# First expert blocks of a two-layer vision transformer worked on inside the last two steps of its front

## What was changed

Blocks 0 to 4 of layer 0 leave the block stage and are placed, part by part, between the parts of the front's steps 14 and 15 on every engine (new `last_steps`). They use PSUM banks 0 and 1, which the embedding has left, for transposes, and for hidden and result. The first table is made one step earlier (step 12), so that loads can begin earlier. The ring is laid out by halves: slots 0 to 3 lie in the patch buffers of the even groups, free first, slots 4 to 7 in those of the odd ones, and SyncE waits for each half by itself. GpSimd issues the results of blocks 0 and 1 ahead of the rows of group 14 and those of 2 and 3 ahead of group 15. ScalarE's 12 pads are written in one piece ahead of its remaining blocks. The block stage begins at block 5. In `last_steps`, e is group 14 and f is group 15. The calls come in the order TensorE, ScalarE, VectorE, GpSimd.

```diff
-        wblk_of = {l.name: [part(xflat[u % 2][u // 2 % 2], 128, u // 4 * l.parts * l.W, l.parts * l.W) for u in range(NB)]
-                   for l in (L0, L1)}
-        xblk = [part(xflat[u % 2][2], 128, u // 2 * 2 * ROW, 2 * ROW).rearrange("p (q w) -> p q w", q=2)
+        wblk_of = {l.name: [part(*slot, l.parts * l.W) for slot in of]
+                   for l, of in ((L0, [(xflat[u // 4][u % 2], 128, u // 2 % 2 * L0.parts * L0.W) for u in range(NB)]),
+                                 (L1, [(xflat[u % 2][u // 2 % 2], 128, u // 4 * L1.W) for u in range(NB)]))}
+        xblk = [part(xflat[u // 4][2], 128, u % 4 * 2 * ROW, 2 * ROW).rearrange("p (q w) -> p q w", q=2)
                 for u in range(NB)]
-        yblk = [part(xflat[u % 2][2], 128, 8 * ROW + u // 2 * 2 * D, 2 * D).rearrange("p (q d) -> p q d", q=2)
+        yblk = [part(xflat[u // 4][2], 128, 8 * ROW + u % 4 * 2 * D, 2 * D).rearrange("p (q d) -> p q d", q=2)
                 for u in range(NB)]
...
+        AMID = 5
+
         def banks(l, i):
 
+            if l is L0 and i < AMID:
+                return 0, 1, 1
             if l is L0 and i >= ALONE:
                 return 0, 1, 2
             return i % 2, 2 + 2 * (i % 2), 6 + i % 2
+
+        def y_of(l, i):
+
+            at = l.block if l is L0 and i < AMID else 0
+            return ps[:, banks(l, i)[2], at:at + l.Q * D]
...
             for i in range(l.early):
+                if l is L0 and i % 4 == 0:
+                    for c in range(CHUNKS):
+                        sp.wait_ge(chunk_used[i // 4][c], GROUPS // 2)
                 for part_ in range(l.parts):
                     load_part(sp, l, i, 0, part_)
...
-            for h in range(2):
-                for c in range(CHUNKS):
-                    sp.wait_ge(chunk_used[h][c], GROUPS // 2)
             sp_blocks(sp, L0, among)
...
                 def alone(i):
-                    return l is L0 and i > ALONE
-
...
+                def t1(i):
+                    b = i % l.unroll
+                    pe.wait_ge(k.blk_in[b], k.in0[b] + 32 * l.parts * (i // l.unroll + 1))
                     if alone(i):
                         pe.wait_ge(k.xT_ready, k.i0 + i)
+                    if l is L0 and i == AMID:
+                        pe.wait_ge(k.y_ready, k.i0 + i)
...
+                def t2(i):
+                    b, p2 = i % l.unroll, i % 2
                     pe.wait_ge(k.xT_ready, k.i0 + i + 1)
                     if alone(i):
                         pe.wait_ge(k.h_ready, k.i0 + i)
+                        if i < AMID:
+                            pe.wait_ge(k.y_ready, k.i0 + i)
...
-                        o = ps[:, banks(l, i)[2], q * D:(q + 1) * D]
+                        o = y_of(l, i)[:, q * D:(q + 1) * D]
                         for f in range(l.FC):
...
+            t1, t2, t3 = block_parts(L0)
+
+            def expert_blocks(l, behind=None, begin=0):
+                t1, t2, t3 = block_parts(l)
+                t1(begin)
+                t1(begin + 1)
+                t2(begin)
+                for i in range(begin, l.blocks):
+                    if i + 2 < l.blocks:
+                        t1(i + 2)
+                    if i + 1 < l.blocks:
+                        t2(i + 1)
+                    t3(i)
                     if behind:
-                        behind(U * j + u)
...
-            FIRST_AT = GROUPS - 3
+                        behind(i)
+
+            FIRST_AT = GROUPS - 4
...
+                if g == FIRST_AT + 1:
+                    pe.wait_ge(T.tables_ready, 1)
...
-                tiles(11, KT)
                 if g == FIRST_AT:
                     first_table(L0)
+                tiles(11, KT)
...
+            def last_steps(g):
+                e, f = (g, 0, g // 2), (g + 1, 1, g // 2)
+                b1(*e)
+                a1(*f)
+                t1(0)
+                b2(*e)
+                t2(0)
+                t3(0)
+                a2(*f)
+                a3(*f)
+                t1(1)
+                r1(L0, *e)
+                t2(1)
+                a4(*f)
+                t3(1)
+                r2(L0, *e)
+                t1(2)
+                r3(L0, *e)
+                t2(2)
+                b1(*f)
+                t3(2)
+                t1(3)
+                b2(*f)
+                t2(3)
+                r1(L0, *f)
+                t3(3)
+                t1(4)
+                r2(L0, *f)
+                t2(4)
+                r3(L0, *f)
+                t3(4)
...
-            j = GROUPS // 2 - 1
-            step(2 * j, 0, j, True, False)
-            step(2 * j + 1, 1, j, False, False)
+            last_steps(GROUPS - 2)
             tables(L0)
...
-            expert_blocks(L0, among)
+            expert_blocks(L0, among, AMID)
...
+            def evict_xT(i):
+                k = K["L0"]
+                act.wait_ge(k.xT_ps, i + 1)
+                if i > 1:
+                    act.wait_ge(k.h_ps, i - 1)
+                copy(xTb[i % 2][:, 0:L0.block], ps[:, banks(L0, i)[0], 0:L0.block]).then_inc(k.xT_ready, 1)
+
+            def last_steps(g):
+                e, f = (g, 0, g // 2), (g + 1, 1, g // 2)
+                a1(*f)
+                evict_xT(0)
+                b2(*e)
+                guess(LNA, g + 1, statsA, logA, guessA)
+                guessB(L0, g)
+                a2(*f)
+                a3(*f)
+                evict_xT(1)
+                r1_x2T(L0, *e)
+                r1_rows1(L0, *e)
+                a4(*f)
+                evict_xT(2)
+                r2(L0, *e)
+                evict_xT(3)
+                b2(*f)
+                guessB(L0, g + 1)
+                r1_x2T(L0, *f)
+                evict_xT(4)
+                r1_rows1(L0, *f)
+                r2(L0, *f)
...
-                    elif PADS[l.name] + 4 * (i - AHEAD) < l.E:
-                        pads(act, l, PADS[l.name] + 4 * (i - AHEAD), PADS[l.name] + 4 * (i - AHEAD) + 4)
...
-            expert_blocks(L0, among)
+            pads(act, L0, 20, L0.E)
+            expert_blocks(L0, among, AMID)
             among.left()
             for g in range(LAST + 1, MG):
...
+            def relu(i):
+                k = K["L0"]
+                dve.wait_ge(k.h_ps, i + 1)
+                if i > 1:
+                    dve.wait_ge(k.y_ps, i - 1)
+                dve.tensor_scalar(hTb[i % 2][:, 0, 0:L0.block], ps[:, banks(L0, i)[1], 0:L0.block], 0.0, None, ALU.max)\
+                    .then_inc(k.h_ready, 1)
+
+            def gated(l, i):
+                k = K[l.name]
+                u, j = i % l.unroll, i // l.unroll
+
+                for q in range(l.Q):
+                    ins = dve.tensor_scalar(xblk[u][:, q, 0:D], xblk[u][:, q, 0:D], xblk[u][:, q, SPREAD:SPREAD + 1],
+                                            xblk[u][:, q, MEAN:MEAN + 1], ALU.mult, ALU.add)
+                ins.then_inc(restored, 1)
+                dve.wait_ge(k.y_ps, k.i0 + i + 1)
+                dve.wait_ge(k.y_out[u], k.y0[u] + 16 * l.Q * j)
+                y = y_of(l, i).rearrange("p (q d) -> p q d", q=l.Q)
+                if l.FC > 1:
+                    dve.tensor_tensor(yblk[u][:, :, :], y,
+                                      wblk_of[l.name][u][:, None, l.W - D:l.W].to_broadcast([128, l.Q, D]), ALU.add)\
+                        .then_inc(y_biased, 1)
+                    dve.wait_ge(y_biased, i + 1)
+                    y = yblk[u][:, :, :]
+                dve.wait_ge(restored, k.i0 + i + 1)
+                for q in range(l.Q):
+                    ins = dve.scalar_tensor_tensor(yblk[u][:, q, :], y[:, q, :], xblk[u][:, q, GATE:GATE + 1],
+                                                   xblk[u][:, q, 0:D], ALU.mult, ALU.add)
+                ins.then_inc(k.y_ready, 1)
...
+            def last_steps(g):
+                e, f = (g, 0, g // 2), (g + 1, 1, g // 2)
+                b1(*e)
+                a1(*f)
+                relu(0)
+                r1(L0, *e)
+                a1_apply(*f)
+                gated(L0, 0)
+                r1_apply(L0, *e)
+                relu(1)
+                a2(*f)
+                a3(*f)
+                gated(L0, 1)
+                st = r2(L0, *e)
+                r2_gate(L0, *e, st)
+                a4(*f)
+                r3(L0, *e, st)
+                r3_slots(L0, *e, st)
+                relu(2)
+                b1(*f)
+                gated(L0, 2)
+                relu(3)
+                r1(L0, *f)
+                r1_apply(L0, *f)
+                gated(L0, 3)
+                st = r2(L0, *f)
+                relu(4)
+                r2_gate(L0, *f, st)
+                r3(L0, *f, st)
+                r3_slots(L0, *f, st)
...
             tables(L0)
-
-            def expert_blocks(l, behind=None):
+            gated(L0, 4)
...
+            def send_results(l, i):
+                k, u = K[l.name], i % l.unroll
+                pool.wait_ge(k.y_ready, k.i0 + i + 1)
+                past(pool, pool_passed)
+                for q in range(l.Q):
```

(147 more changed lines are left out.)

6 lines of the change are left out of this document (removed).

## The computation

```python
h = _L0_tok_ref(x, W, b, class_token, pos_embed)          # patches (2352) @ W.T, class token, * pos_embed
h = h + attn0(_layernorm(h))                              # softmax attention within an image, + its input
# experts of layer 0: 32 of them, two for each token
sel = sigmoid(xt @ expert_sel.T)
sel_val, sel_idx = top_k(sel, 2)
w = zeros((T, E)).at[arange(T)[:, None], sel_idx].add(sel_val)
hid = relu(einsum('td,edh->teh', xt, keys))               # d = H = 128
h = h + einsum('teh,te,ehv->tv', hid, w, values)
h = h + attn1(_layernorm(h))                              # decay-weighted sum of the past, times a norm
h = h + ffn1(_layernorm(h))                               # 2 of 16 experts, width 512, gelu
```

## Where the time went without the edit

| | before |
|---|---|
| median of 3 runs | 1315.8 us (1313.36 to 1320.43) |
| profiled execution, its own time | 1325.63 us |
| its span in the trace | 1323.9 us |
| TensorE matmul busy | 1006.1 us (76%) |
| VectorE busy | 848.0 us (64%) |
| GpSimd busy | 642.4 us (49%) |
| ScalarE busy | 487.7 us (37%) |
| mean DMA traffic | 187 GB/s |

### Profiler output for the unedited kernel

How to read it: one execution, slowest core, us unless ns; L and a number is a source line. 1 busy time by engine, 2 the same in 40 slices (tenths; PEclk the granted TensorE clock), 3 DMA queues, 4 the chain that set the end, 5 groups by cost and what they waited for, 6 DMA issues and landing times.

```text
span 1323.9 us, 21976 instructions
## 1 busy us (share of the span) xinstructions
PE 1006.1 (76%) x6211; PEld 832.5 (63%) x6211; DVE 848.0 (64%) x3297; ACT 487.7 (37%) x1331; POOL 642.4 (49%) x640
## 2 busy tenths in 40 slices
PE   6999999999999445665775555466516999999995
PEld 3576666666666435555665455465515999899995
DVE  1587777777788534445674555466634777877785
ACT  1344344434443211111433223255412555555553
POOL 1034455345544445555545565455562554554554
PEclk9999999999999657777875676667757999999998
DMA  9756655565530425556875553154335676887793
GB/s 374 268 195 206 223 195 193 198 224 192 201 118 18 124 81 168 152 169 207 247 211 155 154 146 96 63 162 141 98 123 203 206 236 216 293 292 266 257 300 123
DMA packets 121049, 247.96 MB, mean 187 GB/s; under 512 B 21787, under 2 KB 88555, under 8 KB 114656
## 3 DMA queue, kind: packets, MB, share of 16 engines
q1 hardware_dynamic: 76224, 190.74, 43.8%
q0 software_dynamic: 19584, 34.70, 7.8%
q10 hardware_dynamic: 25120, 21.12, 5.4%
HBM read 203.03 MB, written 47.46 MB: 189 GB/s over the span
## 4 chain that ended last, share of the span: by engine, by line
PE 37%; DVE 27%; issue 13%; another core or an unknown queue 11%; DMA 5%; SPq 3%; ACT 2%; ACTq 1%; DVEq 1%; POOL 0%; POOLq 0%
PE ps L674 6%; PE ps L871 6%; PE ps L671 5%; PE ps L853 3%; DVE xin L1698 3%; DVE xin L1717 3%; PE ps L719 2%; PE ps L707 2%; PE ps L735 2%; DMA xin<-lists_L 2%; DVE x_lo L1692 1%; DVE ntok L1356 1%; PE ps L834 1%; DMA xrest<-in_x_rest 1%
## 5 line engine op out<-in xcount | busy, mean ns | idle before, releaser
L1930 POOL DMA_INDIRECT results_L<-xin x322 | 317.0, 985 | 300.2 <-DVE xin L1717 201.7
L1916 POOL DMA_INDIRECT lists_L<-rows,slots x250 | 281.1, 1125 | 332.8 <-issue 313.2
L871 PE MATMUL ps<-xin,hTb 128*128 128x128 f32 x1604 | 230.6, 295 | 57.2 <-DVE hTb L1677 20.0
L871 PEld LDWEIGHTS ps<-xin,hTb 128*128 128x128 f32 x1604 | 213.7, 209 | 63.7 <-issue 41.1
L674 PE MATMUL ps<-xin,w_emb 128*128 128x512 f32 x384 | 182.0, 606 | 10.0 <-DMA w_emb<-in_w_main 10.0
L1176 ACT ACTIVATE hTb<-ps,xin 128x256 f32<-128x256 f32 x320 | 125.7, 476 | 153.7 <-PE ps L853 133.2
L853 PE MATMUL ps<-x_hi,x_lo 128*128 128x256 f32 x320 | 99.5, 311 | 17.2 <-DVE x_lo L1692 13.4
L674 PEld LDWEIGHTS ps<-xin,w_emb 128*128 128x128 f32 x384 | 68.3, 193 | 68.9 <-issue 58.9
L1045 ACT ACTIVATE xTb<-ps 128x256 f32<-128x256 f32 x81 | 30.8, 382 | 209.6 <-remote 110.2
L834 PE MATMUL ps<-ident,xin 128*128 128x128 f32 x322 | 76.1, 326 | 37.1 <-DMA xin<-lists_L 23.9
L1698 DVE TENSOR_SCALAR xin<-xin 128x128 f32<-128x128 f32 x322 | 101.0, 358 | 0.0
(11 more groups left out here) (259 smaller groups left out, 2061.8 us busy)
## 6 DMA issues: line engine op xcount, KB each, us to landing
xin<-in_x_main SPq DMA_DIRECT2D x48, 1536.0 KB, 6.5
xin<-in_w_L SPq DMA_DIRECT2D x80, 578.0 KB
xin<-in_w_L SPq DMA_DIRECT2D x89, 128.0 KB
xin<-lists_L SPq DMA_DIRECT2D x80, 132.0 KB
xin<-in_w_L ACTq DMA_DIRECT2D x73, 128.0 KB
xin<-in_difference SPq DMA_DIRECT2D x13, 640.0 KB
xin<-in_distance SPq DMA_DIRECT2D x13, 640.0 KB
x_hi<-results_L SPq DMA_DIRECT2D x11, 640.0 KB
```

The costliest lines, as they stand in the source:

```text
L871: mm = pe.matmul(o, hTb[p2][:, f, q * 128:(q + 1) * 128], w2[:, f * D:(f + 1) * D], start=(f == 0), stop=(f == l.FC - 1))
L1916: pool.indirect_dma_start(out=lists[l.name], out_offset=bass.IndirectOffsetOnAxis(ap=slots_of(l, g, h)[:, t, k:k + 1], axis=0), in_=buf[:, ...
L1930: pool.indirect_dma_start(out=results[l.name], out_offset=bass.IndirectOffsetOnAxis(ap=xblk[u][:, q, PLACE:PLACE + 1].bitcast(U32), axis=0 ...
```

## Forecast, written ahead of the run

The prediction took the wait for SyncE's pads and block 8's load, behind the front's tail, as the bound. It summed 1315.8 + 5 (parts) - 3 (clock) - 1 (pads) = 1316.8 us, range 1306 to 1327.

## On the chip

Slower: a run takes 0.86% more time than it did.

| | before | after |
|---|---|---|
| median of 25 runs each | 1317.92 us | 1329.14 us |
| ratio, with 95% interval | 1 | 1.0086 (1.0063 to 1.0110) |
| profiled execution, span | 1323.9 us | 1311.7 us |

The changed kernel is slower by 0.86%, about 11 us. A single execution scatters by more than that (1306.98 to 1327.61 us before, 1317.10 to 1339.91 after), and the profiled ones fell on the wrong sides of their medians. So the spans aren't compared; the traces are compared up to the first load of block 8, and the whole times by their ratios.

The account below looks back on a forecast made before the run.

Parts of the forecast that it names:

- the tail's parts: In the front's tail, 427 to 473 us, the in-order queues lose a third of TensorE's 15 us share: +5 us.
- a higher clock: In the front's tail, busier TensorE may keep a higher clock: a third of 22.4 us falling to 13.6, -3 us.
- quicker pads: Behind the front's last step, eight fewer result scatters beside SyncE's 20 pads may quicken those: -1 us.
- blocks 0 to 4 were not on the path: Behind the front, these blocks run under the wait for pads and block 8's load; pulling them forward leaves TensorE idle later.
- the later pace stayed: In the block stage behind block 8, the loads keep their lead, so the pace is unchanged; no time was priced.
- 7.7 us of VectorE for five blocks: VectorE's work moved into the front's tail: about 1.8 us a block, 7.7 us in all, fitting its idle time.
- 15 us for TensorE: TensorE's work moved into the front's tail: eight matmuls of 0.38 us a block, 15 us for five, fitting idle time.

## Review

### Why the prediction was wrong where it was, and right where it was

The prediction summed the tail's parts (+5 us), a higher clock (-3 us) and quicker pads (-1 us) to no change, 1316.8 us. Measured over 25 runs each the change makes the kernel 0.86% slower (1317.92 to 1329.14 us), which lies above the range given, 1306 to 1327 us.

**The main cause.** All blocks from block 8 on wait for SyncE's 20 pads behind the front, and the front now ends later: the first pad went out at 489.7 instead of 475.8 us, +13.9. The pads then took 3.8 us less (22.45 for 26.25), and block 8's first load was issued 9.7 us later. That is near the measured loss: 0.86% of 1317.9 is 11.3 us, with 8.3 to 14.5 as its interval. The other kernels bear it out. If the time of that first load in a kernel's trace is taken from the kernel's median time, 812.9 us are left before the change and 814.3 after it. On the two chips of the experiments 793.9 to 797.6 us are left in five kernels, whose first loads of block 8 lay anywhere between 501.0 and 516.8 us. Only the kernel with the early table and loads, and none of the parts, is off: 802.9 us.

**Right: blocks 0 to 4 were not on the path.** The prediction had them hidden under the pads. With all work of TensorE, ScalarE and VectorE on these five blocks left out of the kernel before, block 8 came no earlier (517.0 us for 508.5), TensorE idled 28 us ahead of it, and the time ratio was 1.0032 (0.9999 to 1.0065). So the change had little to win but quicker pads, and each microsecond in the front was a loss. Right too: the later pace stayed, as the 812.9 and 814.3 us behind block 8's first load say.

**Wrong: the price of the tail.** The term was 5 us, a third of TensorE's share of the parts, less 3 for the clock. (Its 7.7 us of VectorE for five blocks should be 9.1 by its own numbers, which enters no sum; its 15 us for TensorE were 10.0 by the busy time that the tail gained.) From the routing matmuls of step 13 to the first pad the tail grew from 51.0 to 60.3 us, by 9.3. It splits in two. With the parts in place, but the results of blocks 0 to 3 scattered behind all rows, it was 53.9 us: the parts cost about 2.9, less than priced. With the scatters in place and the parts left out it was 56.4 us: the scatters cost about 5.4 by themselves, and had no term at all. The sum, 8.3, is most of the 9.3 (against the early loads alone, whose tail was 50.2 us, it is 3.7 and 6.2 of 10.1). It doesn't hold place by place, though: without the parts the scatters cost 4.7 us in step 14 and 0.7 in the last step, with them 1.2 and 5.3. The prediction counted engine time and took the GpSimd queue, with its idle time, as free. In the changed kernel the largest single loss on the chain is a late signal in the last step: the logits were over at 476.5 us by TensorE's row, and VectorE read them at 481.85, while four result scatters followed ten row scatters without a pause; with the results moved behind, the same step took 0.04 us (474.15 to 474.19). The Trainium skill, "Perfetto Trace Analysis", section "Summary: the profiler window per engine type", says that TensorE's end is an estimate and that the propagation of semaphores isn't in an engine's row. The trace agrees: what was lost stands only in the idle time of the engine that waited, as "remote".

**Wrong: the loads had no term.** The change loads four blocks 30 us earlier (first load at 399.9 instead of 429.8 us), into step 13. There an eviction of ScalarE waited 3.7 us for transposes that were over, TensorE stood still for 3.3 us and took 1.95 us for matmuls that had taken 1.04; steps 12 and 13 grew from 52.9 to 57.3 us, by 4.4. Moving the table alone gave 52.1 us and a ratio of 0.9990 (0.9958 to 1.0022). The early loads with it, and no parts, gave 54.1 us and 1.0043 (1.0013 to 1.0072). Holding the loads of the changed kernel back until the embeddings were over took the stall away (52.6 us), but the tail grew by 5.2 us in its place (65.5 for 60.3), and the ratio, 1.0054 (1.0025 to 1.0084), isn't clearly better. That isn't a price of loads as such: in the kernels without parts and without results in the tail, the tail took 50.0 us with all early loads in it and 50.2 with half of them.

**Wrong: the clock.** It was to pay back 3 us. Over the whole tail the granted clock was 0.60 before (424.8 to 475.8 us) and 0.64 after (429.4 to 489.7). TensorE was busier, 34.3 us for 24.3, but the tail was longer too, and in its second step the clock was 0.50 as before. The Trainium skill, "TensorE: Matmul & The Clock Gate", section "What's actually happening", says that the throttled state is the default and that activity releases it. The trace of the change agrees in direction only: 10 us more of busy time, broken up by waits, moved the mean from 0.60 to 0.64. Two other kernels with the parts in the tail don't: with the results behind all rows it was 0.60 at 34.5 us of busy time, and with the late loads 0.59 at 38.2.

**Mis-sized, in the right direction: the pads.** They were to gain 1 us from eight fewer scatters beside them, and gained 3.8 from four fewer. Their time follows the number of GpSimd scatters beside them: 11 scatters 22.5 us, 15 scatters 26.3, 19 scatters 32.2 (results behind all rows), 21 scatters 36.4 (blocks left out). That is (36.44 - 22.45) / 10 = 1.4 us for each on the average. The other traces agree: 22.2 and 22.9 us with 11 scatters, 25.2 and 25.6 with 15. It is also why sending the results behind all rows didn't help: the tail fell by 6.4 us, the pads rose by 9.7, and the ratio stayed at 1.0090 (1.0058 to 1.0122).

**What is not settled.** With the traffic of the change and no parts the first load of block 8 was 3.0 us late against the same point before, and the time unchanged (1.0004, 0.9967 to 1.0042). Against the changed kernel, leaving the parts out brought that load 6.5 us forward and all of the lost time back, though the parts' own share of the tail was 2.9. The parts without loads and scatters beside them were not run, so how the loss divides between parts and traffic stays open. With five blocks left out of the kernel before, block 8's load was 8.4 us later and the time only 4 us longer, while the early loads alone gave 1.0043 with no delay at that point in their one trace. One trace for each kernel can't settle this. The stall of step 13 was 3.1 to 3.3 us in the two kernels with parts and early loads, and 1.7 to 1.8 in the two without parts, though the parts stand behind it; no run says why. Why dense scatters slow the other queues is not shown, and a signal isn't late beside all of them: with the traffic alone the logits of the last step were over at 471.96 us and read at 472.00, in the middle of 14 scatters without a pause.

### What to carry to other kernels

Work that waits behind a gate (here pads and tables that all later loads need) may cost nothing where it is; leave it out once, and see whether the gate opens earlier, before moving it into the chain that leads to the gate. Look also at what slips into the gap: here it was the scatters, and they slowed the pads. Price a move by all that comes along, DMA issues and scatters too: an idle queue is not a free place when its traffic slows the signals of the engines on the path. A row's end isn't the time at which its reader is told; look for "remote" in the idle time of the reader.

### What the runs showed of the hardware

- While GpSimd issued indirect DMAs without a pause (one each 1.3 us), SyncE's queue, whose small instructions otherwise take 0.02 to 0.33 us, went on in steps of about 0.70 us for long stretches. Results behind all rows: with 20 scatters from 481 to 506 us the slow stretch was 485.8 to 509.1; in the changed kernel, with scatters from 489 to 504 us, it was 495.7 to 505.0. The kernel before shows it too, in its chain of waits (start, us, queue and line), for the register loads of the pads ahead of and beside the scatters of group 15:

```profile
474.63 0.15 SPq L525
...
485.33 0.71 SPq L525
486.07 0.72 SPq L525
```

- In such stretches a semaphore of TensorE could become visible 4 to 5 us behind the modelled end of its matmul (410.5 to 414.9 us and 476.5 to 481.85 us in the changed kernel, 443.9 to 448.6 with the traffic alone). It wasn't so each time: with the traffic alone another was seen after 0.04 us.
- The granted clock was 0.50, which is 1.2 GHz, from 457 to 473 us, with TensorE busy 5.3 us before the change and 9.9 us after it; in the changed kernel it stayed there until the first pad at 489.7.
